# Turning normalised tokens by DMA instead of on TensorE, with normalisation further ahead

## The edit

Tiles 0 and 1 are still turned on TensorE. From tile 2 on, each normalised group is written to DRAM (`xn`), and, when the four groups of a tile are there, eight DMA transposes bring the tile back with channels on partitions (`turn`); TensorE waits once for each tile, for all eight. Two more buffers (`XA`) lie where weights are loaded late in phase 1, so four tiles are in rotation up to tile 13. Normalisation goes 6 to 8 groups ahead in place of 2. The store to `xnt` follows once a tile has been turned (`spill`). `extract` runs in three parts between other work of VectorE; two evacuations at the start of a sequence go from VectorE to ScalarE; the last store of y is split in two.

```diff
--- before.py
+++ after.py
...
+    xn_h = nc.dram_tensor("xn", [S, T, C], BF16, kind="Internal").ap()
...
+    XA = [sb("XA%d" % i, [128, NCH, 512], BF16, c0) for i in range(2)]
...
-    P_DVE = (0, 2, 8, 10, 12, 14)
+    P_DVE = (8, 10, 12, 14)
...
-    P_AT = (0, 2, 4, 5)
+    P_AT = (1, 2, 4, 5)
...
+    NR = NTILES - 4
+
+    def xt(ti):
+        r = ti % 4 if ti < NR else ti % 2
+        return XF[r][:, :, 16:528] if r < 2 else XA[r - 2]
+
+    def xt_user(ti):
+
+        return ti - 4 if ti < NR + 2 else ti - 2
+
+    def xw_count(gg, r):
+
+        return sum(g % 3 == r for g in range(NS, gg + 1))
+
+
+    def norm1(gg):
+        m = gg + (6 if gg < 11 else 7 if gg < 14 else 8)
+        return m if m < NGG else None
+
+    def norm2(gg):
+        return {10: 17, 13: 21}.get(gg)
 
 
     def tensor(pe):
...
             weight_half(2 + h)
             for gg in range(NS):
                 v_half(gg, h)
-                if h == 1 and gg == 4:
-                    x_transposes(NS)
                 if h == 1 and gg > 0:
                     kv(gg - 1)
         for gg in range(NS, NGG):
-            pe.wait_ge(sem["dv_xt"], gg + 1)
+            if gg % GPT == 0:
+                pe.wait_ge(sem["d_t"], 16 * NCH * (gg // GPT - 1))
             for h in range(2):
                 k_half(gg, h)
                 v_half(gg, h)
-                if h == 0 and gg + 1 < NGG:
-                    x_transposes(gg + 1)
             kv(gg - 1)
 
         pe.wait_ge(sem["d_wt"], 16 * 2 * len(P2W))
@@ -273,9 +297,9 @@
                     kv(NGG - 1)
                 if i == 0 and dc == 4:
...
+            if gg >= NS + 3:
+                dve.wait_ge(sem["d_xw%d" % (gg % 3)], 16 * xw_count(gg - 3, gg % 3))
+            elif gg >= 3:
                 dve.wait_ge(sem["pe_t"], gg - 2)
             dve.wait_ge(sem["dv_nmr"], gg + 1)
             dve.tensor_scalar(xn_tm[gg % 3], x_tm[gg % 4], st["rstd"][p], st["nmr"][p],
                               ALU.mult, ALU.add).then_inc(sem["dv_xn"], 1)
 
...
         def x_evacuate(gg):
-            ti, col = gg // GPT, 16 + 128 * (gg % GPT)
+            col = 128 * (gg % GPT)
             dve.wait_ge(sem["pe_t"], gg + 1)
-            if gg % GPT == 0 and ti >= 2:
-                dve.wait_ge(sem["pe_v"], job(GPT * (ti - 1) - 1, 1) + 1)
-                dve.wait_ge(sem["d_xn%d" % (ti % 2)], 16 * (ti // 2))
-            dve.tensor_copy(XF[ti % 2][:, :, col:col + 128],
+            dve.tensor_copy(xt(gg // GPT)[:, :, col:col + 128],
                             PB[7][:, :]).then_inc(sem["dv_xt"], 1)
 
...
-        def extract(s):
-            dve.wait_ge(sem["pe_kv"], (s + 1) * NG)
-            for b, n in ((0, 3), (1, 3), (2, 2)):
-                kvp = PS[4 + b][:, 0:n * KVS].rearrange("p (n w) -> p n w", w=KVS)
-                pr = slice(3 * b, 3 * b + n)
-                dve.tensor_copy(kvblk[s][0:64, pr, 0:64], kvp[0:64, :, 0:64])
-                dve.tensor_copy(kvblk[s][64:128, pr, 64:128], kvp[64:128, :, 64:128])
-                c0 = 34 * 3 * b
-                dve.tensor_copy(km[s][0:64, c0:c0 + 34 * n - 33:34], kvp[0:64, :, 128])
-                m = dve.tensor_copy(km[s][64:128, c0 + 1:c0 + 34 * n - 32:34],
-                                    kvp[64:128, :, 128])
-            m.then_inc(sem["dv_ext"], 1)
+        def extract(s, b):
+            if b == 0:
+                dve.wait_ge(sem["pe_kv"], (s + 1) * NG)
+            n = (3, 3, 2)[b]
+            kvp = PS[4 + b][:, 0:n * KVS].rearrange("p (n w) -> p n w", w=KVS)
+            pr, c0 = slice(3 * b, 3 * b + n), 34 * 3 * b
+            dve.tensor_copy(kvblk[s][0:64, pr, 0:64], kvp[0:64, :, 0:64])
+            dve.tensor_copy(kvblk[s][64:128, pr, 64:128], kvp[64:128, :, 64:128])
+
+            dve.tensor_copy(km[s][0:64, c0:c0 + 34 * n - 33:34], kvp[0:64, :, 128])
+            dve.tensor_copy(km[s][64:128, c0 + 1:c0 + 34 * n - 32:34],
+                            kvp[64:128, :, 128]).then_inc(sem["dv_ext"], 1)
...
-        for gg in (8, 9):
-            stats(gg)
+        stats(NS)
+        for gg in range(NS, NS + 6):
+            if gg + 1 < NS + 6:
+                stats(gg + 1)
             apply(gg)
         dve.wait_ge(sem["d_mu"], 16)
         dve.tensor_scalar(omu, mu, -1.0, 1.0, ALU.mult, ALU.add)
-        x_evacuate(8)
         for gg in range(NS, NGG):
             if gg > NS:
                 k_feature(gg - 1, 1)
-            if gg + 2 < NGG:
...
+                if norm2(gg - 1):
+                    apply(norm2(gg - 1))
+            if norm1(gg):
+                stats(norm1(gg))
+            if gg > NG and gg % NG == 1:
+                extract(gg // NG - 1, 0)
             if gg == NGG - 2:
...
-            if gg + 1 < NGG:
-                x_evacuate(gg + 1)
-            if gg + 2 < NGG:
-                apply(gg + 2)
+            if norm1(gg):
+                apply(norm1(gg))
             if gg > NG and gg % NG == 1:
-                extract(gg // NG - 1)
...
+                if j == len(P2W) - 1:
+
+                    gp.wait_ge(sem["pe_v"], 2 * GPT * NR)
+                    for r in (2, 3):
+                        gp.wait_ge(sem["d_xn%d" % r], 16 * (NR // 4))
...
+        def spill(ti):
+            s, i, r = ti // NT, ti % NT, ti % 4
+            if ti < 2:
+                sp.wait_ge(sem["dv_xt"], GPT * (ti + 1))
+            else:
+                sp.wait_ge(sem["d_t"], 16 * NCH * (ti - 1))
+            if ti >= 4:
+                sp.wait_ge(sem["d_xn%d" % r], 16 * (ti // 4))
+            sp.dma_start(xnT_h[s, :, :, i * TT:(i + 1) * TT], xt(ti)).then_inc(
+                sem["d_xn%d" % r], 16)
+
+        def turn(ti):
+
+            s, i, u = ti // NT, ti % NT, xt_user(ti)
+            for r in range(3):
+                sp.wait_ge(sem["d_xw%d" % r], 16 * xw_count(GPT * (ti + 1) - 1, r))
+            if u >= 0:
+                sp.wait_ge(sem["pe_v"], job(GPT * (u + 1) - 1, 1) + 1)
+                sp.wait_ge(sem["d_xn%d" % (u % 4)], 16 * (u // 4 + 1))
+            for c in range(NCH):
+                sp.dma_start(xt(ti)[:, c, :],
+                             xn_h[s, i * TT:(i + 1) * TT, c * 128:(c + 1) * 128],
+                             transpose=True).then_inc(sem["d_t"], 16)
+
+        for gg in range(4, NGG):
+            if gg >= NS:
+                s, r = rows(gg)
+                sp.wait_ge(sem["dv_xn"], gg + 1)
+                sp.dma_start(xn_h[s, r, :], xn_tm[gg % 3]).then_inc(sem["d_xw%d" % (gg % 3)], 16)
+            if gg + 4 < NGG:
                 load_x(gg + 4)
-            if gg % GPT == GPT - 1:
-                ti = gg // GPT
-                s, i, q = ti // NT, ti % NT, ti % 2
-                sp.wait_ge(sem["dv_xt"], gg + 1)
-                sp.dma_start(xnT_h[s, :, :, i * TT:(i + 1) * TT],
-                             XF[q][:, :, 16:528]).then_inc(sem["d_xn%d" % q], 16)
-            if gg == NGG - GPT:
-
-                sp.wait_ge(sem["pe_v"], 2 * (NGG - GPT))
-                sp.wait_ge(sem["d_xn0"], 16 * (NTILES // 2))
-                load_xf(0)
...
+        for r in range(4):
+            sp.wait_ge(sem["d_xn%d" % r], 16 * (NTILES // 4))
...
+                if ga < NGG - 1:
+                    sp.wait_ge(sem["dv_y"], 2 * ga + 2)
+                    sp.dma_start(y_h[s, r, :], xb[ga % 3]).then_inc(sem["d_y%d" % (ga % 3)], 16)
+
+        for h in range(2):
+            sp.wait_ge(sem["dv_y"], 2 * NGG - 1 + h)
+            sp.dma_start(y_h[s, r, HS[h]], xb[(NGG - 1) % 3][:, HS[h]]).then_inc(
+                sem["d_yl"], 16)
         for p in range(3):
```

More of the change, by code:

```diff
@@ L17 @@
     "d_id", "d_mu", "d_bo", "d_rw0", "d_rw1", "d_rb0", "d_rb1", "d_w0", "d_w1", "d_w2", "d_w3", "d_w4",
[2 rows of a table removed]
+    "d_w5", "d_w6", "d_w7", "d_wt", "d_x0", "d_x1", "d_x2", "d_x3", "d_xw0", "d_xw1", "d_xw2", "d_t",
+    "d_xn0", "d_xn1", "d_xn2", "d_xn3",
+    "d_xf0", "d_xf1", "d_r0", "d_r1", "d_r2", "d_y0", "d_y1", "d_y2", "d_yl",
     "pe_t", "pe_k", "pe_v", "pe_kv",
@@ L172, in k_half @@
         def k_half(gg, h):
-            n, q = job(gg, h), gg // GPT % 2
-            ts = slice(16 + gg % GPT * 128, 144 + gg % GPT * 128)
+            n, X = job(gg, h), xt(gg // GPT)
+            ts = slice(gg % GPT * 128, gg % GPT * 128 + 128)
             if 4 <= n < 2 * NS:
@@ L182, in k_half @@
             for c in range(NCH):
-                m = pe.matmul(PS[b][:, :], XF[q][:, c, ts], WT["wk"][:, c, HS[h]],
+                m = pe.matmul(PS[b][:, :], X[:, c, ts], WT["wk"][:, c, HS[h]],
                               start=(c == 0), stop=(c == NCH - 1))
@@ L197, in v_half @@
             for c in range(NCH):
-                m = pe.matmul(PS[b][:, :], XF[q][:, c, ts], WT["wv"][:, c, HS[h]],
+                m = pe.matmul(PS[b][:, :], X[:, c, ts], WT["wv"][:, c, HS[h]],
                               start=(c == 0), stop=(c == NCH - 1))
@@ L206, in kv @@
             if gg > 0 and g == 0:
-                pe.wait_ge(sem["dv_ext"], gg // NG)
+                pe.wait_ge(sem["dv_ext"], 3 * (gg // NG))
```

(96 more changed lines are left out.)

## The computation

```
xn  = (x - mean(x)) / sqrt(var(x) + 1e-5)            # per token, C = 1024
q, k, v = xn @ wq.T, xn @ wk.T, xn @ wv.T            # 16 heads of 64
qf, kf  = elu(q) + 1, elu(k) + 1
kv      = sum over tokens of kf^T v                  # per head and sequence
att     = (qf @ kv) / (qf . sum(kf) + 1e-6) @ wo.T + bo
xprev   = xn of the token before (0 for the first)
xr, xk  = mu_r*xn + (1-mu_r)*xprev,  mu_k*xn + (1-mu_k)*xprev
ffn     = sigmoid(xr @ W_r.T) * (relu(xk @ W_k.T)**2 @ W_v.T)
y       = x + att + ffn
```

## The kernel as it stood

| What | Value |
|---|---|
| Time, median of 3 runs | 1671.47 us (1669.27 to 1704.42) |
| Profiled execution: its own time | 1668.04 us |
| Its span on the slowest core | 1666.0 us (1664.2 to 1666.3 over the 8 cores) |
| PE busy | 1629.0 us (98% of the span) |
| DVE / ACT / POOL busy | 1097.4 / 807.0 / 169.1 us (66% / 48% / 10%) |
| Chain that ended last | PE 94%, DVE 2%, ACT 1%, issue 1%, DMA 1% |
| Transposes of tokens (L169) | 512 on PE; 2% of the chain |
| Granted TensorE clock | nine tenths or more in every slice |
| DMA | 174.71 MB, mean 105 GB/s; main queue 33.0% of the 16 engines' span |

### Profiler output for the unedited kernel

One profiled execution on the slowest core, in us unless ns is written; L12 is line 12 of the kernel. 1 busy time (PEld: TensorE's weight loads), 2 busy tenths in 40 slices (PEclk: granted clock), 3 DMA queues, 4 the chain that ended last, 5 costly groups with the idle time before them and its releaser, 6 DMA issues.

```text
span 1666.0 us, 26750 instructions; the slowest of 8 cores (1664.2 to 1666.3 us)
## 1 busy us (share of the span) xinstructions
PE 1629.0 (98%) x8368; PEld 763.5 (46%) x8368; DVE 1097.4 (66%) x1761; ACT 807.0 (48%) x1439; POOL 169.1 (10%) x91
## 2 busy tenths in 40 slices
PE   4999999999999999999999999999999999999998
PEld 2455555455554444444444444444444444444443
DVE  5445555655557676686866768676686766767664
ACT  6556666666665534434344343444434344353440
POOL 0000000000000111120111111111110110201101
PEclk9999999999999999999999999999999999999999
DMA  8546765765332333233332323223322333232321
GB/s 248 179 94 129 136 142 129 129 146 123 94 102 85 85 102 92 83 100 80 115 92 81 102 81 114 80 80 102 93 96 78 98 92 106 89 86 97 92 80 64
DMA packets 92761, 174.71 MB, mean 105 GB/s; under 512 B 5456, under 2 KB 66896, under 8 KB 91600
## 3 DMA queue, kind: packets, MB, share of 16 engines
q1 hardware_dynamic: 82224, 162.52, 33.0%
q0 software_dynamic: 10400, 10.49, 5.6%
HBM read 131.05 MB, written 52.43 MB: 110 GB/s over the span
## 4 chain that ended last, share of the span: by engine, by line
PE 94%; DVE 2%; ACT 1%; issue 1%; DMA 1%; SPq 0%; DVEq 0%; ACTq 0%
PE B L357 13%; PE B L329 13%; PE B L343 13%; PE B L269 13%; PE B L198 13%; PE B L183 13%; PE B L295 13%; PE B L210 2%; PE B L169 2%; PE B L303 1%; PE B L316 0%; DMA ae<-rec 0%; ACT sq L658 0%; DMA x_tm<-x 0%; DVE ae L422 0%
## 5 line engine op out<-in xcount | busy, mean ns | idle before, releaser
L844 POOL TENSOR_TENSOR xb<-xb,bo_bc 128x1024 f32<-128x1024 f32 x64 | 157.3, 2458 | 1099.9 <-DMA xb<-x 940.6
L183 PE MATMUL B<-WT_wk,XF 128*128 128x512 bf16 x1024 | 242.4, 381 | 1.8 <-DVE WT_wk L379 1.8
L198 PE MATMUL B<-WT_wv,XF 128*128 128x512 bf16 x1024 | 240.9, 379 | 1.7 <-DVE kf_tm L430 1.7
L343 PE MATMUL B<-WT_wvf,k_act 128*128 128x512 bf16 x1024 | 239.3, 379 | 0.0
L329 PE MATMUL B<-WT_wr,xr 128*128 128x512 bf16 x1024 | 239.3, 379 | 0.0
L813 ACT ACTIVATE th<-B 128x512 f32<-128x512 f32 x128 | 76.1, 595 | 325.0 <-PE B L329 221.7
L295 PE MATMUL B<-xk,WT_wkf 128*128 128x512 bf16 x1024 | 227.7, 379 | 0.0
L269 PE MATMUL B<-XF,WT_wq 128*128 128x512 bf16 x1024 | 224.3, 379 | 0.4 <-DVE qm L568 0.4
L785 ACT ACTIVATE ae<-ae 128x512 f32<-128x512 f32 x128 | 80.2, 630 | 190.4 <-DVE ae L591 190.2
L430 DVE SCALAR_TENSOR_TENSOR kf_tm<-B,ae 128x512 bf16<-128x512 f32 x128 | 88.5, 691 | 114.1 <-ACT ae L680 114.1
L295 PEld LDWEIGHTS B<-xk,WT_wkf 128*128 128x128 bf16 x1024 | 98.9, 98 | 123.8 <-issue 6.8
(11 more groups left out here) (73 smaller groups left out, 1756.2 us busy)
## 6 DMA issues: line engine op xcount, KB each, us to landing
x_tm<-x SPq DMA_DIRECT2D x64, 512.0 KB, 5.2
xb<-x SPq DMA_DIRECT2D x64, 512.0 KB, 3.7
y<-xb SPq DMA_DIRECT2D x64, 512.0 KB, 2.8
xnt<-XF SPq DMA_DIRECT2D x16, 1024.0 KB, 7.9
ae<-rec SPq DMA_DIRECT2D x64, 256.0 KB, 5.6
XF<-xnt SPq DMA_DIRECT2D x14, 1056.0 KB, 8.6
wst<-wk SPq DMA_DIRECT2D x4, 1024.0 KB, 10.7
wst<-wv SPq DMA_DIRECT2D x4, 1024.0 KB, 18.7
```

The lines of the kernel that those rows point to most:

```text
L183: m = pe.matmul(PS[b][:, :], XF[q][:, c, ts], WT["wk"][:, c, HS[h]], start=(c == 0), stop=(c == NCH - 1))
L198: m = pe.matmul(PS[b][:, :], XF[q][:, c, ts], WT["wv"][:, c, HS[h]], start=(c == 0), stop=(c == NCH - 1))
L343: m = pe.matmul(PS[2 + par][:, :], k_act[:, c, gs], WT["wvf"][:, c, HS[par]], start=(c == 0), stop=(c == NCH - 1))
L844: gp.tensor_tensor(xb[ga % 3], xb[ga % 3], bo_bc, ALU.add).then_inc(sem["gp_xb"], 1)
```

## Measured

New time over old: 1.0184, so slower.

The kernel became slower: 1705.89 us in the median of all 5 executions, against 1669.27 us of the kernel before. Executions over 1.5% longer than the kernel's fastest, in which some cores were granted a lower clock than the rest, are left out of every ratio and of the times behind it; of the kernel with the new sequence ends alone, one execution remains. Without them the medians are 1699.70 and 1668.9 us, and the ratio is 1.0184 with a 95% interval of 1.0151 to 1.0216, some 31 us. The profiled execution took 1699.7 us; its cores span 1675.6 to 1698.2 us, where those of before lay within 2.1 us of each other. Their mean went from 1665.3 to 1686.1 us: some 21 us are lost by the average core, and the rest is that the slowest now lies further from the others.

What follows compares the result with a forecast made beforehand. TensorE was taken to bound the kernel, busy 99.37 of 100 us at full clock. From 1671.5 us, 25 for transposes and 2 for the ends come off and 5 of waiting is added: about 1650 us, 8 in 10 between 1641 and 1676.

Steps and rivals of the forecast that it cites:

- The step that failed: Phase 1 DMA path: store and eight turned transfers fit into the 29.4 us of four groups, hidden by 6 to 8 groups' lead.
- The saving: TensorE's eight transposes in each of 56 groups from group 8 on: 0.45 us each, 25 us less.
- The first turned tile: Its groups are normalised in the v pass, some 10 us before TensorE wants them; 5 us of waiting charged once.
- the sum: Whole kernel: 1671.5 - 25 - 2 + 5, about 1650 us.
- The ends: Smaller parts at the sequence ends and the split last store: some 2 us given back, an estimate.
- The strongest way to slower: A tile's turned transfers run serially, 42 us against 29.4; TensorE waits some 13 us at 14 tiles; near 1825 us.

## Review

### Why the prediction was wrong

I predicted 1650 us (1641 to 1676), a gain, and gave 13% to slower by over 2%; the kernel became 1.84% slower. That this still falls within the 2% to which I gave 84% is luck: I meant a saving.

**Main cause.** SyncE issues the eight turned transfers of a tile (a burst) one after another, and is held until the last is issued; that takes long where they meet the weight loads of phase 2, and the loads of x, next in its program, are issued late. A burst holds SyncE for 10 to 12.9 us where no weights are in flight and, on the slowest core, for 16.5 to 26.9 us beside them; eight plain copies of the same bytes hold it for 3.7 to 5.7 us, and once, just behind a weight load, for 14.1. During that time no load of x is issued. ScalarE takes its work in order and waited 58.1 us for x on the slowest core, ahead of the exponentials for the present group; from these VectorE makes kf = elu(k) + 1 and so frees the PSUM bank of the next k product, and TensorE waited 28.5 us for that. With the weights kept out of phase 1, phase 2 could start 29.3 and 32.6 us earlier on the two cores compared; with the weights started only between the bursts the ratio to the kernel before fell from 1.0184 to 1.0039; with plain copies, which leave the data unturned, it was 1.0025.

**The step that failed** was "with turned transfers at two or three times the plain time, store and turn fit, and the lead of 6 to 8 groups hides them". Alone, they do fit: 10 to 12.9 us in a tile of 29.4. But I asked only whether the turned tile would be there in time, and after the second turned tile TensorE indeed never waited for one. I put at nothing what SyncE and the DMA engines would leave undone meanwhile; on the slowest core it was the 28.5 us above. The share of the DMA engines was 0.60 before, with the weights in it; it became 0.96, and the loads of x, in the same program behind the burst, were late.

**The saving was right.** A group went from 7.80 to 7.36 us, and 56 x 0.45 = 25 us left TensorE's work.

**The first turned tile was mis-sized.** I charged 5 us; it held TensorE for 10.5 us, and the second for 4.2 us more.

**The clock was not in the sum.** After long waits the granted clock dropped to the lower level, 1.2 GHz: a k product then took up to 634 ns in place of 379, and the mean over 260 to 300 us was 0.87 of full speed. From the long run of v products at 69 us to the first q product, phase 1 took 35 us longer on the slowest core of after than on that of before (500.1 against 464.9 us). Waits of TensorE in that stretch, 46.4 us after and 1.7 before, account for 44.7 us and the saving for -25; the 15 us that remain I put down to the lower clock. No run isolates them, but in the trace the starts of 68 slowed products of 512 columns lie further apart than at full clock, by some 14 us in sum.

**The ends were under-sized.** I gave them 2 us; alone they take 5.5 us off (1660.8 against 1666.3 us on the longest core).

**The strongest way to slower** had the right suspect and the wrong mechanism. I had eight transfers land one after another, 4.7 us each, TensorE waiting at every tile, and 1825 us. They overlap (the first eight had all landed 13.0 us after the first was issued); what is lost goes through the loads of x.

**Moving the late loads is no cure.** With x issued by ScalarE, its waits for x fell from 58.1 us to 11.7, but most bursts up to 410 us grew to 24 to 29 us, TensorE waited 64.7 us for turned tiles, and the kernel took 1718.98 us. The loads that ScalarE issued landed after 9.5 us in the median, in place of 5.9. The Trainium skill (DMA: Bandwidth & Descriptors, Rules for kernel authors) says that spreading transfers over issuing engines gives no more bandwidth, since they run on the same DMA engines. This trace agrees.

The Trainium skill (Advanced Engine Details and Errata, X-Bar Transpose (TRN2)) says that transposing transfers are as fast as plain ones. Here they were not: with no weights beside, the eight of the first turned tile held SyncE for 10.11 us and had all landed 13.0 us after the first issue, plain copies in their place 3.65 and 8.7 us, and the measurement decides.

What stays open: the 0.0039, 6.5 us, by which the kernel with weights between the bursts is still above the kernel before. There x meets the weights (33.3 us of ScalarE's waits on one core), the first tile costs its 10 us, and the clock drops; how these share was not tried. About half may not be of the kernel's making: in five of its ten executions two or four cores were granted 0.978 or 0.979 and the longest span was among theirs, and the median of the other five is 1671.65 us, 3.0 us above the 1668.65 us of the kernel before.

### What to carry to other kernels

When work moves from a busy engine to DMA, ask what else the issuing queue and the DMA engines have to do in that stretch, not only whether the moved data arrive in time. An engine that takes its instructions in order turns a late prefetch, meant for many steps ahead, into a stall of the present step: look for the prefetch that stands ahead of urgent work in its program. Before paying for deeper prefetch, see what runs beside it, here one-time weight loads, and try them at another time.

### What the runs showed of the hardware that was not expected

- A turned transfer of 128 KB breaks into small packets. After, 67296 packets were under 512 B; with plain copies 8160. Over 112 transfers that is (67296 - 8160) / 112 = 528 each.
- Issuing a turned transfer took SyncE at least 1.14 us and up to 5.49 us, where a plain load of 512 KB took 0.38 us (median). In the burst at 94.82 us, with no weights beside, one issue took 1.23 us in the median; in that at 442.03 us, beside two weight loads, 3.39 us: the issue itself is held back.
- Beside two weight loads, eight plain copies landed after 12.9 us in the median, eight turned transfers after 14.1 us; but the plain ones were issued in 4.34 us and the turned ones in 26.94 us.
- The time for which a burst held SyncE went with the weight loads beside it: 10.0 to 11.8 us with none, 16.5 to 23.1 us with one of 1,024 KB, 26.94 us with two, all of the same 1,024 KB of turned data.
